# Moving an expert tile's down products behind the value products, and the copy of their sum to the head of the next chunk

## The diff under test

In TensorE's program the down products of tile i - 3 stand behind the value products of their chunk instead of ahead of them. In VectorE's program the copy of the down sum out of PSUM moves from the end of the expert work of one chunk to the head of the next chunk, and handles tile i - 4 there. The waits themselves stay as they are.

```diff
@@ TensorE
                         if 0 <= i - 2 < NTILES:
                             hidden_to_features(b, i - 2)
+                        if c >= PV_LAG:
+                            weigh_values(b, c - PV_LAG)
                         if 0 <= i - 3 < NTILES:
                             down(b, i - 3)
-                        if c >= PV_LAG:
-                            weigh_values(b, c - PV_LAG)
@@ VectorE
+                        if 0 <= i - 4 < NTILES:
+                            rows_out(b, i - 4)
                         if 0 <= i < NTILES:
                             rows_low(b, i)
                         if 0 <= i - 1 < NTILES:
                             gate_times_up(b, i - 1)
                         if 0 <= i - 2 < NTILES:
                             hidden_low(b, i - 2)
-                        if 0 <= i - 3 < NTILES:
-                            rows_out(b, i - 3)
```

## The computation

```python
xn = _layernorm(x, axis=-1)
s = _L0_attn_ref(xn, w_qkv, b_qkv, w_out, b_out)       # causal softmax attention
...
scores = jnp.einsum('bsd,ed->bse', x, w_gate_router)
topk_scores, topk_idx = jax.lax.top_k(scores, TOP_K)   # TOP_K = 2
...
gate = jnp.einsum('bsd,efd->bsef', x, w_gate_proj)
up = jnp.einsum('bsd,efd->bsef', x, w_up_proj)
hidden = jax.nn.silu(gate) * up
out = jnp.einsum('bsef,edf,bse->bsd', hidden, w_down_proj, weights)
...
g = _silu(_L0_ffn_ref(xn, w_gate_router, w_gate_proj, w_up_proj, w_down_proj))
x = x + s * g
```

## Where the time went without the edit

| | before |
|---|---|
| median of 3 runs | 731.71 us (730.23 to 736.47) |
| profiled execution | 729.88 us, span 728.0 us |
| TensorE products busy | 608.8 us (84%) |
| ScalarE busy | 441.5 us (61%) |
| VectorE busy | 396.8 us (54%) |
| GpSimd busy | 238.7 us (33%) |
| mean granted clock of TensorE | 0.923 |

### One profiled run, no edit

How to read it: one execution, slowest core, us unless ns; L and a number is a source line. 1 busy time by engine, 2 the same in 40 slices (tenths; PEclk the granted TensorE clock), 3 DMA queues, 4 the chain that set the end, 5 groups by cost and what they waited for, 6 DMA issues and landing times.

```text
span 728.0 us, 14287 instructions
## 1 busy us (share of the span) xinstructions
PE 608.8 (84%) x4526; PEld 377.7 (52%) x4526; DVE 396.8 (54%) x1250; ACT 441.5 (61%) x776; POOL 238.7 (33%) x369
## 2 busy tenths in 40 slices
PE   0763999998965999999887799999897599999967
PEld 0641655553754655554566455554385455555336
DVE  6671465545685346453787145553758434443476
ACT  2543777778341777778642467778835277777931
POOL 6471212127273121216356021113717312111630
PEclk9985999999988799999998699999989879999987
DMA  9349865623247867442317749452314666634231
GB/s 297 116 127 182 134 126 109 132 62 95 88 121 130 148 168 145 99 98 76 115 66 155 146 97 195 106 113 68 102 66 125 114 107 177 139 91 97 75 115 59
DMA packets 61325, 87.02 MB, mean 120 GB/s; under 512 B 10290, under 2 KB 50356, under 8 KB 61108
## 3 DMA queue, kind: packets, MB, share of 16 engines
q1 hardware_dynamic: 55092, 69.12, 43.0%
q0 software_dynamic: 6144, 16.79, 8.2%
HBM read 32.26 MB, written 27.66 MB: 82 GB/s over the span
## 4 chain that ended last, share of the span: by engine, by line
PE 66%; DVE 15%; ACT 6%; issue 6%; DMA 3%; SPq 2%; POOL 1%; ACTq 0%; POOLq 0%
PE ps L766 17%; PE ps L748 12%; PE ps L297 11%; PE ps L298 7%; PE ps L299 7%; PE ps L654 5%; ACT probs L954 3%; PE ps L677 3%; DVE qk_parts L1121 2%; DMA q_stack<-shift_low 1%; DVE attn L1260 1%; SPq L381 1%; DVE ffn L1215 1%; DVE products L1130 1%; DMA second<-y_rows,slot 1%
## 5 line engine op out<-in xcount | busy, mean ns | idle before, releaser
L954 ACT ACTIVATE probs<-ps 128x1024 f32<-128x1024 f32 x288 | 289.1, 1027 | 41.2 <-PE ps L748 41.0
L533 POOL TENSOR_SCALAR_AFFINE_SELECT probs<-probs 128x256 f32<-128x256 f32 (+1 forms) x168 | 71.9, 442 | 341.6 <-ACT probs L954 341.0
L766 PE MATMUL ps<-probs,values 128*32 128x512 f32 (+3 forms) x1536 | 161.3, 516 | 13.0 <-ACT probs L954 8.2
L748 PE MATMUL ps<-q_stack,k_stack 50*128 50x512 f32 (+3 forms) x768 | 122.1, 408 | 13.9 <-DMA q_stack<-shift_low 9.3
L1184 DVE TENSOR_TENSOR xst_lo<-ps,xst_hi 128x256 fp32r<-128x256 f32 x92 | 39.1, 425 | 120.7 <-ACT xst_hi L904 120.4
L748 PEld LDWEIGHTS ps<-q_stack,k_stack 50*128 50x128 f32 x768 | 61.6, 195 | 60.1 <-ACT probs L954 30.5
L514 POOL DMA_INDIRECT xs_rows<-tokens,slot x64 | 66.8, 1043 | 66.9 <-DVE slot L1108 48.6
L904 ACT ACTIVATE xst_hi<-ps 128x256 fp32r<-128x256 f32 x92 | 35.4, 385 | 69.5 <-PE ps L654 69.5
L1198 DVE TENSOR_TENSOR ht_lo<-ps,ht_hi 96x128 fp32r<-96x128 f32 x92 | 26.4, 287 | 82.7 <-ACT ht_hi L916 82.7
L654 PEld LDWEIGHTS ps<-ident,xs 128*128 128x128 f32 x184 | 19.8, 150 | 85.5 <-issue 85.5
L766 PEld LDWEIGHTS ps<-probs,values 128*32 128x32 f32 x1536 | 35.6, 110 | 48.4 <-issue 24.7
(11 more groups left out here) (168 smaller groups left out, 1120.0 us busy)
## 6 DMA issues: line engine op xcount, KB each, us to landing
q_stack<-qk_parts SPq DMA_DIRECT2D x96, 128.0 KB
k_stack<-qk_parts SPq DMA_DIRECT2D x96, 128.0 KB
xs<-xs_rows SPq DMA_DIRECT2D x92, 128.0 KB, 3.2
y_rows<-y SPq DMA_DIRECT2D x92, 128.0 KB, 1.8
tokens<-in_x SPq DMA_DIRECT2D x4, 1024.0 KB, 5.5
res<-in_x SPq DMA_DIRECT2D x4, 1024.0 KB, 5.4
out<-ffn SPq DMA_DIRECT2D x16, 256.0 KB, 2.9
xs_rows<-second SPq DMA_DIRECT2D x1, 2944.0 KB, 18.7
```

What stands on the lines that cost most here:

```text
L533: last = nc.gpsimd.affine_select(out=diagonal, in_=diagonal, compare_op=ALU.is_ge, fill=0.0, base=0, pattern=[[0, diagonal.shape[1]], [1, ...
L748: last = nc.tensor.matmul(ps[:, 2 * (n % 2) + side, col:col + q1 - q0], ks[at, p, j * P:(j + 1) * P], qs[at, p, q0:q1], start=True, stop=True)
L766: last = nc.tensor.matmul(ps[VW * h:VW * (h + 1), 4 + q0 // CH, q0 % CH:q0 % CH + q1 - q0], values[:, j, quad * QUAD + h, :], prob_slot(2 ...
L954: nc.scalar.activation(prob_slot(n), ps[:, 2 * (n % 2):2 * (n % 2) + 2, :], ACT.Exp).then_inc(exp_done, 1)
```

## A guess before measuring

TensorE was taken to bound the expert tiles. A net loss of 0.1 to 0.2 us in each of 4 x 20 chunks (8 to 16 us), plus some 5 us, less about 3 us, gave 745 us (735 to 758, 8 in 10).

## Timing with the edit

Slower: a run takes 6.0% more time than it did.

The changed kernel takes 775.61 us (median of 4 runs, 773.23 to 780.23) against 730.97 us for the kernel before: 1.060 times the time, 95% interval 1.0546 to 1.0659. The forecast was 745 us with a range up to 758 us, so the direction held and the size did not. The profiled execution took 777.16 us, with a span of 775.0 us and a mean granted clock of 0.910.

A forecast was written before the change was run, and what follows sets the result against it.

The forecast's parts named there:

- The gap that closes: In each expert chunk the down products' 0.21 us wait and their first product's extra 0.26 us go: 0.47 us saved.
- The gap that opens: Next chunk's gate products wait 0.32 us for VectorE's down-sum copy, plus 0.26 us first product: about 0.6 us lost.
- VectorE's own queue: In 16 chunks a 0.69 us copy of heads, in others norm work, may delay the down-sum copy: some 5 us.
- The last chunks: At each sequence's end, chunks without gate products give back about 3 us.
- The strongest way to the other side: Copy starts before last down product drains, gate products pay no start-up: 0.47 us saved against 0.3 lost, about 720 us.

## Review

### Why the direction was right and the size wrong

The kernel was forecast to become slower, at 745 us, and took 775.61 us: the forecast loss of 14 us became 45 us. The main cause is the new wait of the gate products for VectorE's copy of the down sum. They share a PSUM bank with the down products, and the change took away the 1.0 us of value products that had covered the copy. In the changed kernel's trace the gate products wait for it 79 times, 48.4 us in all, where no such wait is listed before. When the copy was made to read a constant instead of the bank, so that nothing waited for it (and the down sums stayed out of the output), the same order of work took 712.33 us instead of 775.61 us and was somewhat faster than the kernel before (ratio 0.974, 0.9675 to 0.9805). The prediction named this wait and its price; three other terms of its sum were off in size, and the first below is the largest.

- **The gap that closes: the wait was right, the first product was not.** The prediction took 0.47 us a chunk as saved: 0.21 us of waiting, and 0.26 us because the first down product would cost 0.12 us instead of 0.38 us. The wait went (in the kernel before it was listed 48 times, 10.6 us in all, and not in every chunk), but behind the value products the first down product costs 0.31 us on the chain without any wait. About 0.28 us a chunk was saved (0.21 + 0.38 - 0.31), 0.19 us less than forecast, and over 80 chunks that is about 15 us. This is the largest step that failed. The trace of the kernel before had a hint: two transposes stood behind the value products there and cost 0.37 us. In the kernel whose copy is not waited for they stand behind the down products and cost 0.22 us. So in both orders the product behind the value products pays, and the change only passed that price on. The Trainium skill, "TensorEngine Tiling (Array Packing)", section "Key Properties", says "Changing tiling mode (not just tile) drains the TensorE". In these chunks the value products are the only ones that use 32 columns of the array at a time, and 0.31 us against 0.12 us fits that; but no run varied the tiling, so this reason is not shown.
- **The gap that opens: right.** Forecast were 0.04 us to the copy, 0.41 us for it, 0.24 us until TensorE goes on, less 0.37 us of transposes, and again a start-up cost of 0.26 us: about 0.6 us a chunk. On the chain a plain chunk (one with no other work of VectorE in the way of the copy) lost the transposes (0.37 us), gained 0.69 us for copy and hand-over, and its first gate product went from 0.09 to 0.35 us: +0.58 us. Together with the first point a plain chunk grew by 0.3 us. The expert stretch of the last sequence (from its first to its last transpose of hidden rows), which has no norm work, grew from 82.8 to 89.5 us at the same granted clock of 0.97: 6.7 us, or 0.34 us in each of 20 chunks. Four times that is 26.8 us where 8 to 16 us were forecast.
- **VectorE's own queue: named, but sized too small.** The prediction gave 5 us to norm pieces and copies of heads that stand ahead of the copy. With only TensorE's half of the change, so that the copy precedes them, the kernel took 760.94 us and no wait was above 0.7 us; with the whole change 775.61 us and waits up to 1.4 us. The copy's place at the head of the next chunk thus costs about 15 us on top. In the four expert stretches together it is 17.1 us (373.0 against 355.9), of which a part is a lower granted clock in the third sequence (0.91 against 0.97). Copies of heads alone don't do it: the last sequence has copies of heads and no norm work, and its gate products wait 9.5 us in all and never over 0.7 us, while in each of the other three they wait 12.5 to 13.6 us and up to 1.4 us.
- **VectorE's half by itself wasn't harmless either.** With only the copy moved to the head of the next chunk, and the down products left ahead of the value products, 743 us at most were expected, since 1.4 us of other products would still cover the copy. The kernel took 757.62 us, 1.0356 of the kernel before (1.0282 to 1.0430). Where a 0.40 us norm piece and the copy of heads precede, the copy of the down sum ends 1.3 us after VectorE came to them (325.30 to 326.64 us in that trace). The listed waits and their start-up cost, 10.3 + 20 x 0.26 = 15.5 us, are a part of the 25.8 us by which the four expert stretches grew over the kernel before. In four chunks read without a listed wait, the first gate product came late as well (0.21 to 0.28 us on the chain, 0.09 us before); how much of the rest that makes is not split up.
- **The last chunks: less came back.** The prediction took 3 us as given back by the last chunks of a sequence, which have no gate products. By the starts of ScalarE's exponentials the last three expert chunks of the four sequences took 30.0 us before and 28.9 us after, so 1.1 us came back.
- **The strongest way to the other side didn't come.** It would have made the kernel about 720 us, and rested on a copy that starts early and on no start-up cost in front of the gate products. The copy starts at the end of the last down product, and the start-up cost came in full (0.35 us).

What stays open: why the granted clock was lower in the third sequence of the profiled execution (0.91, before 0.95), worth a few us. In the trace of the changed kernel the extra slow part comes right behind a long wait for the copy: from 486 to 488 us TensorE was busy for 0.72 us of 2, since the copy stood behind the norm's moments, and from 490 to 496 us the granted clock was 0.50, the lower of the two levels (1.2 GHz). One trace shows that order, and it is not shown that the wait caused it. The lower clock isn't the main cause of the loss: the first expert stretch grew by 11.5 us at a granted clock of 1.00 before and after, and the kernel whose copy nobody waits for has a lower mean granted clock (0.905) and is 63 us faster.

### What to carry to other kernels

When a product is moved away from a wait, look at who waits for its result next: the distance that hid the evacuation of a shared PSUM bank is lost on the other side of the product. Here the cost of the move followed from the work that stood between each producer and its consumer, before and after and on both sides of the moved product, and not from the closed gap alone. An evacuation that the critical engine waits for should stand ahead of the work in its queue that nobody waits for: with the copy behind norm pieces and copies of heads this kernel took 775.61 us, with the copy ahead of them 760.94 us.

### What the runs showed of the hardware that was not expected

A product of the full array costs 0.15 to 0.2 us more on the chain behind the value products than behind another such product, with no wait: the first down product 0.31 us against 0.12 us, the two transposes 0.37 us against 0.22 us. In both orders one such change remains in each chunk, and the price with it: the transposes paid it before, the down products after.

With the copy made to read a constant, so that nothing waited for it, a chunk took 3.32 us against some 3.75 us in the kernel before. So the new order would be worth 0.4 us a chunk if the copy need not be waited for. The Trainium skill, "PSUM — Partial Sum Buffer", section "PSUM bank collisions raise a hardware error", says that PSUM is to be guarded by semaphore per bank and quadrant, not by address. By that rule the free half of the same bank would not do for the down sum; no run here tried it.
